# Table gathers issued in other portions, and weight splits made by runs of chunks

### What does this kernel compute?

```python
e = jnp.stack([tbl_0[ids[:, 0]], ..., tbl_38[ids[:, 38]]], axis=1)   # (1024, 39, 16)
x0 = xk = e
for idx, (W, b) in enumerate(params):                 # W: (39, fk, 128), fk = 39, 64, 64
    z = jnp.einsum('bhd,bkd,hks->bsd', x0, xk, W) + b[None, :, None]
    z = jax.nn.relu(z)
    if idx != n_layers - 1:
        xk, d = z[:, :half, :], z[:, half:, :]        # half = 64
        direct.append(d)
    else:
        direct.append(z)
z = jnp.sum(jnp.concatenate(direct, axis=1), axis=-1)
h = jnp.concatenate([z, dense_ctx], axis=1)
h = jnp.maximum(h @ W_top1 + b_top1, 0.0)
h = jnp.maximum(h @ W_top2 + b_top2, 0.0)
y = h @ W_top3
```

### What was edited?

The second block's gathers are issued as 20 ahead of the first tile, 10 in it and 9 in the second tile (before: 13, 13, 13). In the loop, a block's four tiles issue 11, 12, 12 and 4 gathers (before: 10, 10, 11, 8). GATHERS_AFTER says how many follow each rest of a tile: after the last rest of layer 1 at most 7 (before 8), after the rests of layer 2 at most 1, 2 and 2 (before 2, 2 and 2), so a tile of 12 issues 8 in layer 1 and 4 in layer 2. In the start, neighbouring chunks of weights are copied, rounded and subtracted by one instruction: 6 instead of 14 copies, 6 instead of 26 roundings, 6 instead of 26 subtractions.

```diff
-GATHERS_AFTER = {1: (0, 1, 0, 0, 8), 2: (2, 2, 2)}
-GATHERS_OF_TILE = (10, 10, 11, 8)
+GATHERS_AFTER = {1: (0, 1, 0, 0, 7), 2: (1, 2, 2)}
+GATHERS_OF_TILE = (11, 12, 12, 4)
+GATHERS_EARLY = (20, 10, 9)
...
+        def runs(places):
+
+            found = []
+            for n, (layer, c) in enumerate(places):
+                if found and (layer, c) == (found[-1][1], found[-1][2] + found[-1][3]):
+                    found[-1][3] += 1
+                else:
+                    found.append([n, layer, c, 1])
+            return found
...
             early = list(range(FIELDS))
-            for f in early[:13]:
+            for f in early[:GATHERS_EARLY[0]]:
                 gather(f)
-            del early[:13]
+            del early[:GATHERS_EARLY[0]]
...
-                    fields = early[:13]
-                    del early[:13]
+                    fields = early[:GATHERS_EARLY[1 + t.first]]
+                    del early[:GATHERS_EARLY[1 + t.first]]
...
-            for n, (layer, c) in enumerate(split_chunks):
-                mm = nc.scalar.copy(w_head[:, n, :], w_loaded[layer][:, c, :])
+            for n, layer, c, count in runs(split_chunks):
+                mm = nc.scalar.copy(w_head[:, n:n + count, :], w_loaded[layer][:, c:c + count, :])
...
-            for n, (layer, c) in enumerate(whole_chunks):
-                nc.vector.tensor_copy(w_whole[:, n, :], w_loaded[layer][:, c, :])
+            for n, layer, c, count in runs(whole_chunks):
+                nc.vector.tensor_copy(w_whole[:, n:n + count, :], w_loaded[layer][:, c:c + count, :])
             dve.wait_ge(s_split_h, 1)
-            for n, (layer, c) in enumerate(split_chunks):
-                last = nc.vector.tensor_tensor(w_rest[:, n, :], w_loaded[layer][:, c, :],
-                                               w_head[:, n, :].bitcast(F32), ALU.subtract)
+            for n, layer, c, count in runs(split_chunks):
+                last = nc.vector.tensor_tensor(w_rest[:, n:n + count, :], w_loaded[layer][:, c:c + count, :],
+                                               w_head[:, n:n + count, :].bitcast(F32), ALU.subtract)
```

### What did one profiled run look like?

The page is one execution under the profiler, slowest core; times in us unless marked ns, Lnnn a source line. Parts: engine busy times, 40 slices in busy tenths (PEclk is TensorE's granted clock), DMA queues, the critical chain, the costliest instruction groups (busy, mean ns, idle before and its releaser), DMA issues.

```text
span 1331.3 us, 15147 instructions
## 1 busy us (share of the span) xinstructions
PE 1248.5 (94%) x4078; PEld 771.2 (58%) x4078; DVE 1092.7 (82%) x993; ACT 665.9 (50%) x724; POOL 912.7 (69%) x581
## 2 busy tenths in 40 slices
PE   0189999997999999999999999999999999999989
PEld 0135656664666666666666666666666666666643
DVE  1249878987889888998899888999899888989850
ACT  1224545554545555555555555556545555455532
POOL 6748868784778778777768778786868755555520
PEclk9999999998999999999999999999999999999999
DMA  7198767889678887898777788888877777777500
GB/s 183 15 219 201 178 165 194 197 200 208 122 189 187 198 193 198 202 214 195 178 179 184 190 195 199 190 203 212 204 173 177 190 191 188 191 194 192 128 0 0
DMA packets 133860, 233.49 MB, mean 175 GB/s; under 512 B 15890, under 2 KB 23043, under 8 KB 133729
## 3 DMA queue, kind: packets, MB, share of 16 engines
q1 hardware_dynamic: 80333, 146.77, 47.5%
q10 hardware_dynamic: 43522, 83.90, 24.1%
q0 software_dynamic: 9984, 2.58, 2.4%
HBM read 229.33 MB, written 6.23 MB: 177 GB/s over the span
## 4 chain that ended last, share of the span: by engine, by line
PE 78%; POOL 7%; DVE 6%; issue 6%; ACT 1%; DMA 1%; DVEq 0%; POOLq 0%; ACTq 0%
PE z_odd L778 34%; PE z_even L778 28%; PE z_even L785 8%; POOL gathered L440 5%; DVE whole L676 3%; PE z_odd L785 3%; POOL rest L453 2%; PE whole_psum L858 2%; DVE rest L683 1%; DVE whole_psum L676 1%; PE x_even L805 1%; PE x_odd L805 1%; PE x_odd L858 1%; PE x_even L858 1%; DMA gathered<-in_tbl,idx 1%
## 5 line engine op out<-in xcount | busy, mean ns | idle before, releaser
L453 POOL TENSOR_TENSOR rest<-whole,head 128x1024 fp32r<-128x1024 f32 x256 | 609.9, 2395 | 272.5 <-ACT head L548 269.5
L676 DVE TENSOR_TENSOR whole<-x_banks,x_rep 128x1024 f32<-128x1024 f32 x480 | 568.4, 1216 | 92.6 <-ACT x_banks L517 84.6
L548 ACT CAST head<-whole 128x1024 fp32r<-128x1024 f32 x256 | 268.8, 1050 | 202.3 <-DVE whole L676 137.2
L440 POOL DMA_INDIRECT gathered<-in_tbl,idx x312 | 300.9, 964 | 94.5 <-issue 88.2
L548 ACT CAST head<-whole_psum 128x1024 fp32r<-128x1024 f32 x160 | 162.3, 1014 | 127.8 <-DVE whole_psum L676 115.4
L778 PE MATMUL z_odd<-whole,w_whole 128*128 128x512 f32 x468 | 219.9, 598 | 5.5 <-DVE whole L676 5.5
L683 DVE TENSOR_TENSOR rest<-whole_psum,head 128x1024 fp32r<-128x1024 f32 x160 | 195.0, 1219 | 23.5 <-ACT head L548 23.3
L778 PE MATMUL z_odd<-head,w_rest 128*128 128x512 f32 x426 | 201.7, 474 | 3.1 <-DVE rest L683 2.1
L676 DVE TENSOR_TENSOR whole_psum<-x_banks,x_rep 128x1024 f32<-128x1024 f32 x160 | 196.1, 1226 | 9.3 <-DMA x_rep<-x_rows 7.9
L778 PE MATMUL z_even<-whole,w_whole 128*128 128x512 f32 x428 | 199.9, 595 | 0.0
L778 PE MATMUL z_even<-head,w_rest 128*128 128x512 f32 x406 | 187.3, 461 | 11.5 <-POOL rest L453 7.2
(11 more groups left out here) (74 smaller groups left out, 897.8 us busy)
## 6 DMA issues: line engine op xcount, KB each, us to landing
x_rep<-x_rows SPq DMA_DIRECT2D x160, 512.0 KB, 9.8
x_rep<-x_rows ACTq DMA_DIRECT2D x160, 512.0 KB, 11.6
x_shift<-x_rows SPq DMA_DIRECT2D x93, 546.0 KB
gathered<-in_tbl,idx POOLq DMA_INDIRECT x312
x_rows<-xt_and_ctx SPq DMA_DIRECT2D x32, 78.0 KB
x_rows<-xt_and_ctx SPq DMA_DIRECT2D x32, 40.0 KB
x_rep<-in_W_top SPq DMA_DIRECT2D x2, 512.0 KB, 12.0
w_k<-in_L_rec_w SPq DMA_DIRECT2D x1, 760.5 KB
```

What stands on the lines that cost most here:

```text
L440: nc.gpsimd.indirect_dma_start(gathered[:, f, :], None, tables[f], bass.IndirectOffsetOnAxis(ap=idx[:, f:f + 1], axis=0)).then_inc(s_gathe ...
L453: nc.gpsimd.tensor_tensor(rest[:, split_slot(product)], whole_slot(product), head[:, split_slot(product)].bitcast(F32), ALU.subtract).then ...
L548: nc.scalar.copy(head[:, split_slot(product)], src).then_inc(s_head, 1)
L676: nc.vector.tensor_tensor(out[0:rows, 0:width, :], xk[0:rows, :].unsqueeze(1).to_broadcast([rows, width, N]), x0, ALU.mult).then_inc(s_pro ...
```

### What were the times without the change?

| | before |
|---|---|
| median of 3 runs | 1328.09 us (1327.33 to 1330.81) |
| the profiled execution | 1333.16 us, its span 1331.3 us |
| PE busy | 1248.5 us (94%) |
| DVE busy | 1092.7 us (82%) |
| POOL busy | 912.7 us (69%) |
| ACT busy | 665.9 us (50%) |
| rests on POOL, L453 | 256 of 2395 ns, 609.9 us busy |
| gathers, L440 | 312 of 964 ns, 300.9 us busy |
| TensorE's granted clock, mean | 0.992 |

### What did the forecast say?

TensorE, 94% busy, was taken to bound the kernel almost throughout; 1328.1 - 2.1 - 1 - 4 = 1321 us, range 1314 to 1329.

### Faster or slower?

The kernel needs nearly the same time, 0.47% less.

The kernel after takes 1322.37 us (median of 6 runs, 1320.41 to 1325.62); the kernel before took 1328.45 us beside it (6 runs, 1327.26 to 1331.18). The ratio is 0.9953, with a 95% interval of 0.9936 to 0.9969: about 6 us faster. The profiled execution took 1325.62 us, its span 1323.8 us against 1331.3 us. So the two traces differ by 7.5 us, a little more than the medians do.

A forecast was written before the change was run, and what follows sets the result against it.

The forecast's parts named there:

- three places where time was to be won: Second block's gathers (2.1 us), the start (1 us), and the pause in the first turn of the loop (4 us).
- 2.1 us: Third tile: TensorE's wait for the emb copy, caused by the late 78th gather, would go; 2.1 us taken off.
- 1 us for shorter weight splits: Start: fewer, longer VectorE splits finish sooner, so the 3.73 us gather ahead of the first transpose shortens; 1 us off.
- The pause in the loop: Loop's first turn: GpSimd's 10.65 us pause stays, but about four gathers less stand behind it; 4 us off.
- a single pause: Loop's first turn: one 10.65 us pause ahead of a gather made TensorE wait 7.02 us for the rest.
- The new portions in the loop cost nothing.: Loop: GpSimd has room for two 1.25 us gathers ahead of a rest; new portions cost and by themselves bring nothing.
- The room of 3.21 us: Layer 2: GpSimd's wait for ScalarE's head before one rest, read as room for two gathers of 1.25 us.
- The strongest way to the other side: Gathers between layer 2's rests delay three of four tiles, some 0.5 us each, 18 tiles: about 1334 us; slower given 0.07.

### Why was the prediction right, and where it missed?

The forecast was 1321 us, within 1314 to 1329, from 1328.1 before; measured were 1322.37 us against 1328.45. The direction and the sum were right, but of the three places where time was to be won two were sized too small, and what the third brought was nearly taken back by a cost that was denied. A rest is GpSimd's subtraction of a product's rounded head, and TensorE waits for it.

**The main cause: the second block's gathers are ready in time.** In the kernel before, TensorE waits in the third tile for a copy of 39 gathered fields. With 20, 10 and 9 gathers instead of 13, 13 and 13 the last is issued early enough (at 154.70 us instead of 163.22), seven of them in GpSimd's idle time ahead of its first rest (17.31 us before, 8.59 after). The time from the third tile's start on TensorE to the next (a step) fell from 41.12 to 36.62 us, the undisturbed value. With the early portions alone put back the kernel took 1329.79 us, against 1322.37. The forecast said 2.1 us, and that the last gather would come about 20 us sooner; it came 8.5 us sooner, which was enough. It took TensorE's direct wait for the price, but the step lost 4.5 us. ScalarE waits for the gathers in its own program (3.18 us before that copy), ahead of heads for the same tile, and the granted clock was 0.96 from 150 to 190 us against 1.00 after; how the remaining 2.4 us divide between the two was not measured. The 7.4 us of the run overstates the part, since the new places behind layer 2's rests, left in, make the last gather later still (44.04 us in that step).

**The start.** The forecast took off 1 us for shorter weight splits; TensorE started 2.0 us sooner in the traces (67.18 against 69.22), and with a split per chunk put back alone it started at 69.03 us and the kernel took 1324.82 us, 2.45 us more. The runs of the two kernels overlap, so the size rests on the traces. The mechanism was as said: VectorE's row of subtractions stretched one of the 39 gathers that set the first transpose, to 3.73 us before, to 4.56 us with the splits put back, and to 1.96 us with runs. The term was sized at about half. Not all others took 0.95 us, as the forecast read: one more, beside VectorE's copies of weights, took 2.03 us before and 1.16 after.

**The pause in the loop.** The forecast took off 4 us: GpSimd's pause ahead of one gather would stay in its tile, as long as before, with four gathers fewer behind it. It stayed in that tile, but not as long. The pause comes ahead of the 114th gather issued and ends 2.5 to 3.4 us after the last packet of the gathers before it. In the old portions the 114th stood in a run of gathers (a pause of 10.65 us, costing TensorE 9.9 us in that step); in the new ones two rests stand between it and the gather ahead, so most of that landing passes while GpSimd works, and the pause is 2.35 us and costs 2.2 us. So 7.7 us were won there. The step that failed is "a single pause": the 227th gather has one too. In the old portions it stood behind 11.4 us without a gather, and nothing showed; now it stands one rest behind a run of gathers, pauses 5.71 us and costs 4.8 us. The net is 2.9 us in place of 4. With four of the second block's gathers taken off GpSimd (these fields were then not looked up by index) both places moved by four gathers; the 114th had no pause, the 227th one of 2.23 us, and the kernel took 1318.01 us, 4.4 us less.

**"The new portions in the loop cost nothing."** This was wrong in a small way that repeats. The room of 3.21 us was read in one tile, the one whose layer 2 also holds VectorE's sum. In the other tiles the last rest of layer 2 had only about 0.75 us of room with no gather between it and the rest ahead. Now two gathers stand there, it starts right behind them and late, and two of four steps of each block rose from 36.62 to 36.86 us, 2.3 us over the kernel. It nearly cancels what the pauses gave: with the loop's portions put back alone the kernel took 1322.12 us, the same as 1322.37 within the spread of the runs. The strongest way to the other side had named this cost, at 0.5 us in three tiles of four.

So the measured gain of 6 us is that of the early gathers (about 4 us, the 6.4 us by which the kernel with the loop's old portions is ahead of the kernel before, less 2.45) and of the splits (about 2.45 us); both are estimates, as runs of one kernel lie up to 9 us apart. That the forecast's sum came out near it was luck: 3 us too little there were made good by 4 us too much in the loop.

TensorE's clock has a share in the price of the long pauses, not of the short one. The stretches of the kernel after behind the first pause and around the second, with length, busy us (and count) of PE, PEld, DVE, ACT and POOL, then granted clock, DMA share and GB/s:

```profile
286.00:290.00 4.00, 3.25 (x14) 2.72 (x15) 4.00 (x5) 1.06 (x1) 3.42 (x3) 1.00 0.09 26
716.00:720.00 4.00, 2.07 (x8) 1.13 (x6) 4.00 (x5) 3.60 (x4) 2.46 (x2) 1.00 1.07 224
720.00:724.00 4.00, 3.08 (x7) 2.48 (x8) 2.96 (x3) 0.70 (x2) 3.51 (x4) 0.61 1.06 272
724.00:730.00 6.00, 6.00 (x20) 3.52 (x19) 3.49 (x3) 1.19 (x2) 5.82 (x4) 0.97 1.05 345
```

At the second pause TensorE was idle for 2.85 us, and behind that the granted clock is 0.61 of 2.4 GHz on average, at 1.2 GHz for part of the stretch; a matmul of 512 columns takes 0.63 us there instead of 0.39 to 0.40. The step lost 4.8 us for a wait of 2.85 us. Before, it lost 9.9 us for a wait of 7.02 us, and the clock behind it was at its lower level:

```profile
317.00:320.00 3.00, 2.04 (x5) 1.66 (x6) 1.23 (x1) 0.00 (x0) 3.00 (x2) 0.50 1.07 223
```

At the first pause after, TensorE waited 1.65 us, the clock stayed at 1.00, and the step lost 2.2 us, little more than the wait.

### What carries over to other kernels?

Price a missed deadline by the whole step of the bounding engine, not by its idle time alone: what stands behind the wait on other engines and, after one of the long waits here, the clock come on top. Read the slack of a place in every tile of the period, since the roomiest one says nothing of the tightest. When an engine pauses for nothing that the profile shows, count the instructions of that kind up to it in two traces: here the count, not the time or the place, was the same, and that turned a stray pause into something that can be moved into idle time.

### What did the runs show that was not expected?

After every 113 indirect gathers of 128 rows, ahead of the 114th and the 227th of 312 (or of 308), GpSimd can pause. Of these twelve places in the six traces nine show it; in the other three the last packet of the gathers ahead had ended 4.9 us or more before the gather was issued. The pause ended 2.5 to 3.4 us after the last packet of the gathers ahead: in the kernel before their last packets moved between 306 and 308 us, none between 308.0 and 310.8, and the 114th gather was issued at 310.83; after, the last packets moved between 714 and 715 us and the 227th was issued at 717.52. Where the gathers ahead had long landed there was no pause:

```profile
725.29 0.97 POOL L440 DMA_INDIRECT gathered<-in_tbl,idx  x1
726.56 0.94 POOL L440 DMA_INDIRECT gathered<-in_tbl,idx  x1 [0.31 <-issue]
...
734.06 4.74 POOL L453 TENSOR_TENSOR rest<-whole,head 128x1024 fp32r<-128x1024 f32 x2 [0.98 <-ACT head L548]
738.93 0.97 POOL L440 DMA_INDIRECT gathered<-in_tbl,idx  x1
```

That is the 227th gather of the kernel before, at 738.93, 11.4 us behind the end of the 226th. It looks like a buffer of fixed size that is filled afresh only once all that is in it has been worked off; no run varied the size of a gather, so that is argued and not shown. The Trainium skill, "DMA: Bandwidth & Descriptors", section "SWDGE vs HWDGE vs iDMA", says that GpSimd writes the descriptors of such transfers into rings in SBUF, which the DMA engines drain. By that the count would follow the descriptors of a gather; the 113 between two pauses here agree with a fixed size, and do not show which.
